# Windowed attention: the negated row maxima reach the query stack by a ScalarE copy to selector rows

## The edit

The transposed maxima now fill PSUM rows 96 to 111 (mtok is 128 wide, with the heads at columns 96 to 111). ScalarE copies these 16 rows to rows 96 to 111 of the query stack, once for every head: 16 x (16 x 128) elements. The key stack has 16 rows in place of the one row of ones: row 96 + j is one for head j and zero for the others. mrow and the transfer per tile are gone; the second score product runs over 112 rows. In ScalarE's slot the order is now: oT copy, this copy, first split (part1), where it was: first split, oT copy. The value projection and the remote product, which reuse the bank, wait for ScalarE's copy where they waited for VectorE's.

```diff
-        mtok = sb("mtok", [P, H], BF16)
-        mrow = sb("mrow", [H, P], BF16)
+        mtok = sb("mtok", [P, P], BF16)
...
-            sp.dma_start(kst[KS:KS + 1, :, :, :].rearrange("p h r n -> p (h r n)").bitcast(F32), ones).then_inc(loaded_1, 16)
+            for r in range(NB):
+                sp.dma_start(kst[KS:KS + H, :, r, :].bitcast(F32), sel).then_inc(loaded_1, 16)
...
-            def shift(t):
-
-                wait_apart(sp, (mrow_ready, done(t)), (st_psum[NP - 1], done(back(t, 4))))
-                sp.dma_start(q_of(t)[KS:KS + 1, :, :], mrow[:, :]).then_inc(shift_loaded[t[1] % 2], 16)
...
+            def shift(t):
+
+                act.wait_ge(mT_psum, done(t))
+                act.wait_ge(st_psum[NP - 1], done(back(t, 4)))
+                act.activation(q_of(t)[KS:KS + H, :, :], p_qkv[KS:KS + H, 0:P // 2].bitcast(BF16).unsqueeze(1).to_broadcast([H, H, P]),
+                               ACT.Copy).then_inc(shift_ready, 1)
...
+                if C:
+                    out_t(c)
+                if T:
+                    shift(m)
                 if Q:
                     part1(r)
-                if C:
-                    out_t(c)
...
-                pe.wait_ge(mrow_ready, done(back(t, 2)))
+                pe.wait_ge(shift_ready, done(back(t, 2)))
...
-                pe.transpose(p_qkv[0:H, 0:P // 2].bitcast(BF16), mtok[:, :], ident_bf[:, :]).then_inc(mT_psum, 1)
+                pe.transpose(p_qkv[:, 0:P // 2].bitcast(BF16), mtok[:, :], ident_bf[:, :]).then_inc(mT_psum, 1)
...
-                pe.wait_ge(shift_loaded[t[1] % 2], halves(t, 16))
+                pe.wait_ge(shift_ready, done(t))
...
-                    q = q_of(t)[0:KS + 1, h, :]
+                    q = q_of(t)[0:KS + H, h, :]
...
-                dve.tensor_reduce(mtok[:, h0:h1], p_x[i % 2][:, 0:(h1 - h0) * w].rearrange("p (h n) -> p h n", n=w),
+                dve.tensor_reduce(mtok[:, KS + h0:KS + h1], p_x[i % 2][:, 0:(h1 - h0) * w].rearrange("p (h n) -> p h n", n=w),
                                   AX_X, ALU.max, negate=True).then_inc(s_max[i], 1)
-
-            def copy_shift(t):
-
-                dve.wait_ge(mT_psum, done(t))
-                dve.wait_ge(shift_loaded[(t[1] - 1) % 2], halves(back(t, 1), 16))
-                dve.tensor_copy(mrow[:, :], p_qkv[0:H, 0:P // 2].bitcast(BF16)).then_inc(mrow_ready, 1)
```

More of the change, by code:

```diff
@@ L69, with build @@
 R_END = R_GR + HD
-def build(nc, x, qk_b, ones, qkv_w, rq_w, rq_b, rkv_w, rk_b, rout_w, rout_b, out_w, c_t, wmod, rows, consts, out):
+def build(nc, x, qk_b, sel, qkv_w, rq_w, rq_b, rkv_w, rk_b, rout_w, rout_b, out_w, c_t, wmod, rows, consts, out):
     ctx = ExitStack()
@@ L197, in build @@
         stack_loaded = [sem("q_stack_loaded"), sem("k_stack_loaded")]
-        shift_loaded = [sem("shift_loaded0"), sem("shift_loaded1")]
         su_dve, su_act, su_pe, su_pool = sem("setup_dve"), sem("setup_act"), sem("setup_pe"), sem("setup_pool")
@@ L214, in build @@
         s_max = [counted(f"s_max{i}", "DVE") for i in range(NS)]
-        mT_psum, mrow_ready = counted("mT_psum", "PE", 1), counted("mrow_ready", "DVE", 1)
+        mT_psum, shift_ready = counted("mT_psum", "PE", 1), counted("shift_ready", "ACT", 1)
         st_psum = [counted(f"st_psum{i}", "PE", 1) for i in range(NP)]
@@ L326, in _ @@
                 sp.sem_inc(stack_loaded[p], 16 * NTERM * Y_BASE)
-                sp.sem_inc(shift_loaded[p], 16 * (Y_BASE - p))
             sp.dma_start(ct[:, :, :], c_t).then_inc(loaded_c, 16)
@@ L385, in slot @@
             def slot(t, stages):
[L386 to L389, removed]
+                r, d = back(t, -2), back(t, 3)
+                Q, D_ = ("Q" in stages, "D" in stages)
                 if Q:
@@ L401, in _ @@
             for n in range(NB):
-                slot((0, n), "QT" if n < 3 else "QTD")
+                slot((0, n), "Q" if n < 3 else "QD")
             with sp.Fori(NB, NT - NB + 1, NB) as i:
                 for n in range(NB):
-                    slot((i, n), "QTD")
-            slot((NT, 0), "TD")
+                    slot((i, n), "QD")
+            slot((NT, 0), "D")
             slot((NT, 1), "D")
@@ L805, in scores_t @@
                     at = (h % 2) * 2 * P
-                    q = q_of(t)[0:KS + 1, h, :]
+                    q = q_of(t)[0:KS + H, h, :]
                     if n % NB:
-                        pe.matmul(p_y[i % 2][:, at:at + P], kst[0:KS + 1, h, (n - 1) % NB, :], q, start=True, stop=True)
-                    ins = pe.matmul(p_y[i % 2][:, at + P:at + 2 * P], kst[0:KS + 1, h, n % NB, :], q,
+                        pe.matmul(p_y[i % 2][:, at:at + P], kst[0:KS + H, h, (n - 1) % NB, :], q, start=True, stop=True)
+                    ins = pe.matmul(p_y[i % 2][:, at + P:at + 2 * P], kst[0:KS + H, h, n % NB, :], q,
                                     start=True, stop=True)
@@ L863, in lat_remote @@
                 if isinstance(t[0], int):
-                    pe.wait_ge(mrow_ready, done(t))
+                    pe.wait_ge(shift_ready, done(t))
                 pe.matmul(p_qkv[:, 0:D + H], loT[:, :], wro[:, :, :].rearrange("p h k -> p (h k)"), start=True, stop=True).then_inc(rem_psum, 1)
@@ L968, in _ @@
             pe.wait_ge(su_dve, SU_ALL)
-            pe.wait_ge(loaded_1, 16)
+            pe.wait_ge(loaded_1, 16 * NB)
             run(pe, slot)
@@ L1280, in slot @@
                     add_eps1(a)
-                if T:
-                    copy_shift(m)
                 if S:
@@ L1408 @@
         "qk_b": np.ascontiguousarray(qk_b),
-        "ones": np.full((1, H * S // 2), 0x3F803F80, np.uint32).view(np.float32),
+        "sel": np.repeat(np.eye(H, dtype=np.uint32) * np.uint32(0x3F803F80), P // 2, 1).reshape(H, H, P // 2).view(np.float32),
         "qkv_w": a["L0_attn_qkv_w"],
```

## The program it belongs to

```python
scores = jnp.einsum('bhnqd,bhnkd->bhnqk', qb, kb) * scale
scores = jnp.where(allowed, scores, NEG)
attn = jax.nn.softmax(scores, axis=-1)
out = jnp.einsum('bhnqk,bhnkd->bhnqd', attn, vb)
```

## Baseline

| | before |
|---|---|
| time, median of 3 runs | 801.52 us |
| time, lowest to highest | 801.08 to 809.94 us |
| profiled execution: its own time / its span | 800.8 us / 798.8 us |
| granted clock, mean | 0.845 |
| TensorE busy | 567.8 us (71%) |
| VectorE busy | 456.5 us (57%) |
| ScalarE busy | 301.3 us (38%) |
| GpSimd busy | 383.7 us (48%) |
| DMA, transfer qst<-mrow: issue to landing, min/median/max | 1.7/2.7/6.9 us, 33 of them |
| DMA, load qst<-scr_q: size of six, median to landing | 128.0 KB, 5.0 us |
| DMA, load kst<-scr_k: size of six, median to landing | 128.0 KB, 4.4 us |

### One profiled run, no edit

The page is one execution under the profiler, slowest core; times in us unless marked ns, Lnnn a source line. Parts: engine busy times, 40 slices in busy tenths (PEclk is TensorE's granted clock), DMA queues, the critical chain, the costliest instruction groups (busy, mean ns, idle before and its releaser), DMA issues. The chain is left out here.

```text
span 798.8 us, 21770 instructions
## 1 busy us (share of the span) xinstructions
PE 567.8 (71%) x7351; PEld 424.4 (53%) x7351; DVE 456.5 (57%) x1301; ACT 301.3 (38%) x864; POOL 383.7 (48%) x552
## 2 busy tenths in 40 slices
PE   2630688787877677968678687878678787878763
PEld 1320566565655454746556465656556565656542
DVE  5440467675754475757556464756556364757454
ACT  1100344444444343535334243534334243535340
POOL 4130346564644454555455353645455253646463
PEclk9855799997998898989888687988889587989895
DMA  7078254334160434333331604343332505142420
GB/s 233 24 241 182 51 83 62 68 62 73 44 85 30 69 67 68 68 62 71 51 70 45 83 29 82 53 71 58 54 70 52 75 30 95 39 86 50 74 41 20
DMA packets 97090, 57.37 MB, mean 72 GB/s; under 512 B 7989, under 2 KB 95181, under 8 KB 96973
## 3 DMA queue, kind: packets, MB, share of 16 engines
q1 hardware_dynamic: 94110, 54.58, 36.8%
q10 hardware_dynamic: 2864, 1.31, 0.7%
HBM read 38.15 MB, written 17.59 MB: 70 GB/s over the span
## 5 line engine op out<-in xcount | busy, mean ns | idle before, releaser
L1170 DVE TENSOR_REDUCE mtok<-p_x 128x3 bf16<-128x480 f32 (+3 forms) x192 | 113.5, 591 | 193.3 <-PE p_x L785 110.1
L595 ACT ACTIVATE pr<-p_y 128x512 f32<-128x512 f32 x232 | 131.8, 600 | 128.3 <-PE p_y L809 127.4
L808 PE MATMUL p_y<-qst,kst 97*128 97x128 bf16 x464 | 80.0, 239 | 94.8 <-DMA qst<-mrow 50.6
L464 POOL TENSOR_TENSOR rstd<-ve,half 128x1 f32<-128x1 f32 x106 | 64.0, 603 | 108.9 <-DVE ve L1091 108.4
L808 PEld LDWEIGHTS p_y<-qst,kst 97*128 97x128 bf16 x464 | 46.8, 106 | 118.9 <-DMA qst<-mrow 57.4
L809 PE MATMUL p_y<-qst,kst 97*128 97x128 bf16 x528 | 89.6, 242 | 20.6 <-DMA qst<-mrow 17.0
L446 POOL TENSOR_TENSOR terms<-qkf,terms 128x512 bf16<-128x512 f32 x34 | 39.3, 1155 | 133.1 <-ACT terms L587 133.1
L454 POOL TENSOR_SCALAR_AFFINE_SELECT pr<-pr 128x512 f32<-128x512 f32 x132 | 87.7, 666 | 3.6 <-ACT pr L595 3.6
L730 PE MATMUL p_qkv<-hT,wqk 128*128 128x256 f32 x280 | 87.6, 467 | 0.9 <-ACT hT L571 0.9
L458 POOL TENSOR_SCALAR_AFFINE_SELECT pr<-pr 128x512 f32<-128x512 f32 x116 | 81.0, 698 | 0.0
L482 POOL TENSOR_TENSOR dif<-local,rem 128x272 f32<-128x272 f32 x34 | 25.8, 758 | 108.6 <-DVE local L1214 108.6
(11 more groups left out here) (146 smaller groups left out, 1187.1 us busy)
## 6 DMA issues: line engine op xcount, KB each, us to landing
qst<-scr_q SPq DMA_DIRECT2D x102, 128.0 KB, 5.0
kst<-scr_k SPq DMA_DIRECT2D x102, 128.0 KB, 4.4
scr_q<-terms SPq DMA_DIRECT2D x17, 384.0 KB, 2.8
scr_k<-terms SPq DMA_DIRECT2D x17, 384.0 KB, 2.7
out_y<-y SPq DMA_DIRECT2D x32, 128.0 KB, 1.8
x_all<-in_x SPq DMA_DIRECT2D x1, 3072.0 KB, 17.5
pr<-in_wmod SPq DMA_DIRECT2D x1, 1024.0 KB, 9.7
x_all<-in_x SPq DMA_DIRECT2D x1, 768.0 KB, 5.8
```

The costliest lines, as they stand in the source:

```text
L464: pool.tensor_tensor(rstd_[:, :], ve_[:, :], half[:, :], ALU.pow).then_inc(s_rstd, 1)
L595: act.activation(pr[:, 2 * i:2 * i + 2, :, :], src, ACT.Exp).then_inc(exp_done[i], 1)
L808: pe.matmul(p_y[i % 2][:, at:at + P], kst[0:KS + 1, h, (n - 1) % NB, :], q, start=True, stop=True)
L1170: dve.tensor_reduce(mtok[:, h0:h1], p_x[i % 2][:, 0:(h1 - h0) * w].rearrange("p (h n) -> p h n", n=w), AX_X, ALU.max, negate=True).then_in ...
```

## Timing with the edit

Faster: a run takes 8.9% less time than it did.

The changed kernel takes 733.51 us (median of 4 runs, 729.22 to 737.05), the kernel before 803.94 us in the same comparison: a ratio of 0.9113, 95% interval 0.9036 to 0.9189. The profiled execution took 729.22 us, its span is 727.2 us.

A forecast was written before the change was run, and what follows sets the result against it. TensorE's own order was taken as the bound, about 22 us a slot. Waits 51 us less, undisturbed slots 27 us more, clock 28 us less, selector loads 3 us more: 49 us less, near 752 us, 8 times in 10 between 722 and 782.

The forecast's parts named there:

- Every second slot pays for the transfer: Nearly every second slot: TensorE waits for the maxima's transfer, 75.7 us in 20 waits, up to 6.3 us.
- Where TensorE stands still, it waits for this transfer: Before the second score product: TensorE's standing still is waiting for the maxima's transfer into the query stack, 75.7 us.
- The transfer queues behind the six stack loads: Transfer of the maxima: it queues behind the six stack loads, so nearly every second slot pays.
- The copy of 2048 elements takes about 1.9 us: ScalarE's added copy on each of 16 partitions: 0.86 ns an element, about 1.9 us.
- The value projection starts 1.1 us later: Value projection: it now waits for ScalarE's copy and starts 1.1 us later than its 466.86.
- the mask on GpSimd 0.6 us more: First query split behind the copy: pushes mask and probability sums back 0.6 us more, 1.7 us in an undisturbed slot.
- Disturbed slots lose 4.5 us each and keep 1.3 us: 16 disturbed slots: each loses waits of about 4.5 us and keeps 1.3 us, 51 us less.
- The clock gives back 28 us: TensorE's matmuls after waits, at clock 0.50: about 2 us shorter in each of 14 slots, 28 us less.
- Selector loads add 3 us at the start: Kernel start: eight selector loads in place of one, an estimated 3 us more.
- the strongest way to the other side: ScalarE's order: copy delays exponentials 3 us in all 33 slots, clock stays low, about 812 us; slower by over 2%: 0.04.
- the price of the copy in undisturbed slots: 16 undisturbed slots: each grows by 1.7 us through the copy on ScalarE, 27 us more.

## Review

### Why the prediction came out right on the direction and the range, and where its terms were off

A slot is the work on one tile, from one transpose of the maxima to the next. In every second slot, here called disturbed, the query stack is loaded.

What decided the time: before, the transfer that brings the negated maxima to the query stack was issued 3.0 to 4.4 us behind the first of six loads of that stack, in 14 of 16 disturbed slots. It landed up to 6.9 us after its issue, and TensorE, which does its work in a fixed order, stood still before the second score product: 67.6 us by the matmuls' waits (50.6 and 17.0 us), 75.7 us by the weight loads'. Behind such a wait, one of 5.69 us, the matmuls ran at a granted clock of 0.50. The copy on ScalarE takes 1.87 us and meets no transfer. The time fell from 803.94 to 733.51 us (ratio 0.9113, 0.9036 to 0.9189), and in the profile from 798.8 to 727.2 us: 35.8 us less standing still, 35.8 us less busy time for the same 7,351 matmuls.

Point by point:

- Every second slot pays for the transfer: right. With the transfer left as it was and only the load of the query stack issued ahead of a store of a finished tile, the kernel took 725.42 us, no more than the changed one. So the cost was not that a transfer is used but when it runs.
- Where TensorE stands still, it waits for this transfer: read too broadly. The 67.6 us are less than a third of the 231.0 us in which TensorE was not busy before; 44.2 us more in the same product were waits for exponentials, and these stayed (46.9 us). The forecast did not count on them.
- The transfer queues behind the six stack loads: this names the smaller part. With the transfer issued by ScalarE, on a queue of its own, the kernel took 779.12 us, 25.2 us less than the 804.35 us of the kernel before beside it, but 62.5 of the 75.7 us of waits stayed. In the 14 slots in which TensorE waited long, the transfer was issued 1.3 us earlier behind the transpose, and the score product still started 5.7 us behind its issue (5.5 us before). So the transfer is late mainly because it runs while the loads are in flight; the DMA share was 0.91 in such a stretch. The Trainium skill says of transfers from different engines (page "DMA: Bandwidth & Descriptors", section "Issuing engines are not separate DMA queues") that they run on the same 16 DMA engines, and the trace agrees. For the forecast it made no difference, as the change takes the transfer away altogether.
- The copy of 2048 elements takes about 1.9 us: right, 1.869 us. The Trainium skill, page "ScalarE: Activation LUTs", section "What ACT_TABLE_LOAD costs", gives 186 ns and 0.833 ns an element for an activation with immediate operands; by this the copy would take an estimated 1.89 us, and the trace agrees.
- The value projection starts 1.1 us later as it waits for the copy, and the mask on GpSimd 0.6 us more, as ScalarE's first split of later queries now stands behind the copy; 1.7 us an undisturbed slot: the first part is right, the second was the step that failed. The value projection starts 2.72 us behind the transpose and not 1.75, 0.97 us later. The first mask starts 0.94 us later (6.44 us behind the transpose, 5.50 before) and nothing comes on top. With the first split put back ahead of the copy the mask still starts at 6.44 us and the kernel took 735.44 us, no less: the second split stands behind the first exponential in ScalarE's order and starts at 4.63 us either way. So the delay of the first split runs within the delay of the score product and does not add to it. Two undisturbed slots grew by 1.0 us, from 17.15 and 17.26 us to 18.21 and 18.30 us; all 15 grew by 0.8 us in the mean, 12.1 us together against 27 us counted.
- Disturbed slots lose 4.5 us each and keep 1.3 us: near. They lost 4.0 us of waits each (64.5 of the 67.6 us) and 2.7 us of standing still, so they kept 1.3 us: 43.8 us less against 51 us counted. The loss was read from the weight loads' waits, which are longer than those of the matmuls.
- The clock gives back 28 us (2 us in each of 14 slots): too small, 35.8 us. The size was near partly by luck, as the 2 us were not worked out from the two stretches at 0.50 beside which they stood: the slot that holds these was busy 7.3 us less after (20.25 to 12.93 us), the mean of the 16 disturbed slots 2.3 us less. The mechanism was right, and was shown without any added transfer: with the copy done three times in every second slot, TensorE stood still 58.6 us more, was busy 43.3 us more, and the kernel took 830.16 us. The Trainium skill, page "TensorE: Matmul & The Clock Gate", section "The HAM clock gate (the "warmup" mystery)", states that the default is the throttled clock and that activity releases it; the rows agree, as 0.50 (1.2 GHz) stands behind a pause of 5.69 us, and the four slots of after compared with it, with pauses of about 1 us at this place, ran at 0.91 to 1.00.
- Selector loads add 3 us at the start: not seen. The first transpose starts at 56.8 us with them and at 56.4 us without; in the other four profiles it starts at 56.2 and 57.3 us with them and at 57.1 us twice without.
- The exponentials come 3 us later and pauses in every slot keep the clock low, the strongest way to the other side, 812 us: did not come. The masks behind the exponentials came 0.94 us later, and the granted clock rose from 0.845 to 0.911.

In sum 49 us were forecast and the profile shows 71.6 us: 14.8 us more from standing still, 7.8 us more from the clock. The largest miss is the price of the copy in undisturbed slots; the disturbed slots' waits, counted too high, took back 7 us of it. The measured 733.51 us is inside the stated 722 to 782 us.

Open: whether the late landing beside the stack loads comes of the DMA engines or of another path that both share was not tried apart, nor was the changed kernel with the stack load ahead of the store. Why some slots of the changed kernel still run at a clock of 0.84 to 0.93 stays open too.

### What to carry to other kernels

Before a small transfer is replaced by engine work, look at what is issued just ahead of it: exchanging two statements of the transfer queue, so that the load of the query stack is issued earlier, took the kernel to 725.42 us, the new copy to 733.51 us. By the profiles the copy saved more in the disturbed slots (80.8 against 71.9 us) but cost 12.1 us in the others, where the early load cost nothing (2.1 us less). A queue of its own for the small transfer gave only a third of the early load's gain (779.12 us, from 804.35), as both queues' transfers are still in flight together. A wait of TensorE of several us has two prices: here, with the copy made three times as long in every second slot, each further 3.7 us of standing still cost 2.7 us more in slower matmuls behind it, so read the busy time of the same matmuls beside the idle time. When two delays start from the same event, find where their paths meet and count the longer one there, not their sum: the split's 0.6 us and the projection's 1.0 us made 0.94 us at the mask.

### What the runs showed of the hardware that was not expected

A small transfer (4 KB, 0.5 us to issue) is slow to land while larger loads are in flight, on whichever queue it is. On the queue of these loads it took 1.7 us from issue to landing at least, 2.7 us in the median and 6.9 us at most; on ScalarE's queue, beside loads issued by another engine, 1.7, 2.8 and 6.4 us. Half of these transfers met no stack load. In the 14 slots in which TensorE waited behind one, the mean from issue to the score product was 5.5 us on the shared queue and 5.7 us on the other; with the loads issued about 3 us earlier it was 3.1 to 4.2 us, where TensorE waited at all.

The second score product over 112 rows in place of 97 took the same time: a median of 219 ns a matmul before and after (L808).
